# Odd tiles' maxima at other half-slots, and other half-slots for casts and expert preparation, in a fused MoE, attention, MoE kernel

## What was changed

It moves operations between half-slots; none is added or taken away. `MAXB` holds the half-slots of the maxima: two pieces of the even tile, then four of the odd one. `PREP` holds where the preparation of each expert's weights begins (the last entry: the attention's weights). `A_STEP`, `I_STEP`: steps behind the start of an attention tile or item, `ax` the cast of the attention input, `lb` and `ol` subtractions on GpSimd of the probabilities and the output. `X_FIRST`, `W_FIRST`: casts of tiles 4 to 7 and the first expert's low part, at the start.

```diff
-PREP = [-99, 0, 14, 24, 32, 44, 56, 70, 86]
+PREP = [-99, 0, 14, 24, 32, 44, 60, 70, 83]
...
-MAXB = (38, 41, 56, 57, 59, 66)
+MAXB = (38, 41, 50, 57, 59, 66)
...
-A_STEP = {'ax': 2, 'xl': 3, 'bo': 6}
+A_STEP = {'ax': 4, 'xl': 3, 'bo': 6}
...
-I_STEP = {'eb': 1, 'ea': 2, 'ma': 1, 'ec': 2, 'hb': 3, 'mc': 2, 'ha': 4, 'lb': 3, 'hc': 5, 'la': 4, 'lc': 5, 'pv': 7, 'o': 8, 'oh': 9, 'ol': 11}
+I_STEP = {'eb': 1, 'ea': 2, 'ma': 1, 'ec': 2, 'hb': 3, 'mc': 2, 'ha': 4, 'lb': 4, 'hc': 5, 'la': 4, 'lc': 5, 'pv': 7, 'o': 8, 'oh': 9, 'ol': 9}
...
-X_FIRST = {'xn': (0, 0, 0, 0), 'xh': (1, 1, 2, 3), 'xl': (1, 1, 2, 4)}
-W_FIRST = {'mx': 0, 'wt': 1, 'wr': 3, 'wb': 5, 'sc': 5, 'hi': 6, 'lo': 6}
+X_FIRST = {'xn': (0, 0, 0, 0), 'xh': (1, 1, 1, 5), 'xl': (1, 1, 2, 4)}
+W_FIRST = {'mx': 0, 'wt': 1, 'wr': 3, 'wb': 5, 'sc': 5, 'hi': 6, 'lo': 5}
```

## The program it belongs to

```python
def moe(x):                      # x: layernormed, 2048 x 256
    w = top_p_weights(softmax(x @ router_w.T), 0.9)          # 8 experts
    return sum(((silu(x @ gate_w[e].T) * (x @ up_w[e].T)) @ down_w[e].T) * w[:, e:e+1] for e in range(8))
def attn(x):                     # 16 heads of 16, 4 key heads, causal, 8 sequences of 256
    q, k, v = x @ Wq.T + bq, x @ Wk.T + bk, x @ Wv.T + bv
    q, k = rope(rms_norm(q)) * q_gain, rope(rms_norm(k))
    return softmax(mask(q @ k.T / 4)) @ v @ Wo.T + bo
x = x + 0.5 * moe(layernorm(x))
x = x + attn(layernorm(x))
x = x + 0.5 * moe(layernorm(x))
```

## Baseline

| what | value |
|---|---|
| median of the runs | 1150.31 us |
| the profiled execution: its own time | 1150.98 us |
| its span in the trace | 1149.1 us |
| PE busy | 1126.0 us (98%) |
| DVE (VectorE) busy | 812.7 us (71%) |
| POOL (GpSimd) busy | 678.1 us (59%) |
| ACT (ScalarE) busy | 577.3 us (50%) |
| L1032 DVE max over one head, x256 | 389 ns, and 139 ns to read its result |
| L1206 POOL low part of the attention input | 0.67 us |
| mean granted TensorE clock | 0.999 |

### Profiler output for the unedited kernel

How to read it: one execution, slowest core, us unless ns; L and a number is a source line. 1 busy time by engine, 2 the same in 40 slices (tenths; PEclk the granted TensorE clock), 3 DMA queues, 4 the chain that set the end, 5 groups by cost and what they waited for, 6 DMA issues and landing times.

```text
span 1149.1 us, 23095 instructions
## 1 busy us (share of the span) xinstructions
PE 1126.0 (98%) x8113; PEld 680.6 (59%) x8113; DVE 812.7 (71%) x1989; ACT 577.3 (50%) x987; POOL 678.1 (59%) x756
## 2 busy tenths in 40 slices
PE   5999999999999999999999999999999999999999
PEld 2566666655565565665665665665655666666556
DVE  7888887878688768668768668768757555554444
ACT  4545444444455555555565465465464554433332
POOL 4636343477577767768758768768656464332322
PEclk9999999999999999999999999999999999999999
DMA  5313100000000000000000000000000000000000
GB/s 184 123 56 110 56 24 1 1 1 2 1 2 2 1 2 1 1 2 2 1 2 1 2 2 2 2 20 1 3 1 1 20 1 1 1 20 1 1 1 19
DMA packets 10687, 19.40 MB, mean 17 GB/s; under 512 B 2768, under 2 KB 7376, under 8 KB 10576
## 3 DMA queue, kind: packets, MB, share of 16 engines
q1 hardware_dynamic: 10576, 17.93, 4.8%
HBM read 15.70 MB, written 2.10 MB: 15 GB/s over the span
## 4 chain that ended last, share of the span: by engine, by line
PE 92%; DVE 3%; issue 2%; POOL 2%; DMA 1%; ACT 1%; SPq 0%; DVEq 0%; POOLq 0%
PE YB L348 28%; PE G L329 28%; PE U L329 27%; PE S L510 2%; PE S L486 2%; PE S L415 1%; PE S L530 1%; PE S L461 1%; PE S L426 1%; POOL RR L1231 1%; PE S L396 1%; DVE TS L768 1%; DMA room<-in_up 1%; POOL HS L1168 0%; PE S L455 0%
## 5 line engine op out<-in xcount | busy, mean ns | idle before, releaser
L1168 POOL TENSOR_TENSOR HS<-TS,HS 128x512 f16<-128x512 f32 x256 | 298.6, 1166 | 329.8 <-ACT HS L590 328.3
L329 PE MATMUL G<-XS,W 128*128 128x512 f16 x1536 | 376.1, 381 | 2.1 <-ACT XS L624 2.1
L348 PE MATMUL YB<-W,HS 128*128 128x256 f16 x3036 | 373.4, 273 | 0.4 <-DVE X L789 0.3
L329 PE MATMUL U<-XS,W 128*128 128x512 f16 x1536 | 373.5, 379 | 0.0
L348 PEld LDWEIGHTS YB<-W,HS 128*128 128x128 f16 x3036 | 291.8, 98 | 72.2 <-issue 1.9
L768 DVE SCALAR_TENSOR_TENSOR TS<-TS,G 128x512 f32<-128x512 f32 x256 | 175.1, 684 | 216.4 <-ACT TS L583 215.8
L590 ACT ACTIVATE HS<-TS 128x512 f16<-128x512 f32 x256 | 160.8, 628 | 253.4 <-DVE TS L773 252.8
L583 ACT ACTIVATE TS<-G,TSC 128x512 f32<-128x512 f32 x256 | 175.5, 686 | 205.0 <-PE G L329 196.6
L329 PEld LDWEIGHTS U<-XS,W 128*128 128x128 f16 x1536 | 150.5, 98 | 181.9 <-issue 1.5
L329 PEld LDWEIGHTS G<-XS,W 128*128 128x128 f16 x1536 | 145.6, 98 | 133.5 <-issue 3.8
L773 DVE SCALAR_TENSOR_TENSOR TS<-TS,U 128x512 f32<-128x512 f32 x256 | 176.1, 688 | 27.4 <-DVE TS L768 0.5
(11 more groups left out here) (184 smaller groups left out, 846.5 us busy)
## 6 DMA issues: line engine op xcount, KB each, us to landing
room<-in_gate SPq DMA_DIRECT2D x4, 512.0 KB, 3.2
room<-in_up SPq DMA_DIRECT2D x4, 512.0 KB, 3.7
room<-in_down SPq DMA_DIRECT2D x4, 512.0 KB, 3.7
QKT<-in_gate SPq DMA_DIRECT2D x4, 512.0 KB, 4.6
QKT<-in_up SPq DMA_DIRECT2D x4, 512.0 KB, 3.3
QKT<-in_down SPq DMA_DIRECT2D x4, 512.0 KB, 3.9
out_y<-X SPq DMA_DIRECT2D x16, 128.0 KB, 1.8
X<-in_x SPq DMA_DIRECT2D x3, 512.0 KB, 5.8
```

What stands on the lines that cost most here:

```text
L329: mm = eng.matmul(bank[:, :], W[:, e, wl, jj, kk * I + m * P:kk * I + (m + 1) * P], flat(XS16[:, b % 2, xl, kk, :, :], 'cq'), start=q == 0 ...
L348: mm = eng.matmul(out, HS[:, j % 2, hl, kk, m * P:(m + 1) * P], W[:, e, wl, 2, kk * D:(kk + 1) * D], start=kk + hl + wl == 0, stop=kk == K ...
L1168: eng.tensor_tensor(HS[:, j % 2, 1, m, :], TS[:, k % 3, :], HS[:, j % 2, 0, m, :], ALU.subtract).then_inc(L['g_lo'].sem, 1)
```

## On the chip

Change in run time: -0.31%.

| | before | after |
|---|---|---|
| median of 7 runs, us | 1150.31 (1149.16 to 1151.62) | 1146.61 (1146.26 to 1147.44) |
| ratio, 95% interval | | 0.9969 [0.9958, 0.9979] |
| span of the profiled execution, us | 1149.1 | 1144.7 |
| PE busy, us | 1126.0 | 1126.0 |

A forecast was written before the change was run, and what follows sets the result against it. TensorE was taken to bound the kernel: 1150.3 us less 4.1 for seven gaps, other moves zero, gives 1146.2, plus 0.4 for small new waits makes 1146.6 us. The range was 1144.7 to 1150.3 us.

The forecast's parts named there:

- TensorE bounds the kernel, so only its gaps count: Mid-kernel, TensorE, busy 98% of the span, has a wait chain of matmuls end to end; only gaps on it count.
- All seven gaps before the second piece go: Before the odd tiles' maxima (L461), 280 to 900 us: all seven waits vanish, 2.1 + 2.0 = 4.1 us.
- The five gaps put down to issue are the same wait: Before L461: the 2.0 us put down to issue was counted as going along with the 2.1 us released by VectorE.
- Adjacency, and not the place, is the cause: Odd tiles' maxima: adjacent pieces share S0 and S1, emptied by VectorE; moving one to half-slot 50 should remove 4.1 us.
- Each maximum takes VectorE about 0.53 us (389 + 139 ns): VectorE emptying S0 and S1 after a piece: four max operations of about 0.53 us each.
- Half-slot 50 is free: Moved first piece: keys' copy ready in time, next user of S0 at 426.25, over 3 us later than maxima need.
- The later cast of the attention input does no harm: Before the transposes: 0.42 us cast, then GpSimd's 0.67 us subtraction, end near 424.2, still ahead of 426.25.
- The strongest way to slower: GpSimd waits for the late cast, delaying 16 tiles' transposes 0.4 us each: 1153.6 us; slower by over 0.2% given 0.08.
- The other moves are worth zero within half a microsecond: Moved preparations and two start-up steps, beside a full TensorE or where VectorE leads: zero, within half a microsecond either way.
- 0.4 us for small new waits: Allowance over the whole kernel for small new waits, raising the sum from 1146.2 to 1146.6 us.

## Review

### Why the prediction was right

The prediction was 1146.6 us, and 1146.61 was measured. **The main cause, in one sentence: in seven batches the second of two adjacent pieces of maxima, which writes the same two banks as the first, no longer makes TensorE wait for VectorE to empty them; with that one constant changed alone the kernel took 1146.36 us against 1150.23 for the kernel before, measured again beside it, and with all the other moves but not this one, 1150.87 us.** Point by point:

- *TensorE bounds the kernel, so only its gaps count.* Held. Its busy time is 1126.0 us before and after, and the profiled span fell by 4.4 us with its idle time.
- *All seven gaps before the second piece go, 2.1 + 2.0 = 4.1 us.* All seven went: none is left. The size was 0.5 us too small: counted from start to start of the matmuls they were worth 4.6 us (five of 0.47, one of 0.82, one of 1.45), since the wait list counts from modelled ends. The medians say 3.7 us with all the moves and 3.9 us with the one alone.
- *The five gaps put down to issue are the same wait.* It was assumed, and a run has shown it: with VectorE's emptying of the first piece cut from four maxima to two, the pieces left where they were, all five closed and the kernel took 1145.75 us.
- *Adjacency, and not the place, is the cause.* With the pair put together again at half-slots 50 and 51 of the changed kernel the time rose to 1160.39 us, 13.8 us over the changed kernel, though no operation was added. Of this, 10.3 us lie before the second piece.
- *Each maximum takes VectorE about 0.53 us (389 + 139 ns).* This step missed. The 389 ns are a mean over even tiles' and wider odd tiles' maxima, and the read of the result runs together with the next maximum, so the two may not be added: the four of an odd piece start 0.38 us apart and take 1.63 us in all, not 2.1. Nothing in the sum hung on it, but a slack worked out so comes out too tight by half a microsecond.
- *Half-slot 50 is free.* Held. VectorE ends at 423.51 and the next user of the banks starts at 425.42.
- *The later cast of the attention input does no harm.* Nearly. It was judged at the even tile only, where the transposes have time. At the odd one GpSimd's subtraction (L1206) ends at 380.15 and the transposes (L404) start at 380.87, 0.13 us after the small transpose ahead of them (L468) instead of the usual 0.05. GpSimd's row, then PE's, of the changed kernel:

```profile
379.48 0.67 POOL L1206 TENSOR_TENSOR XA<-XNA,XA 128x256 f16<-128x256 f32 x1
```

```profile
380.74 0.22 PE L468 MATMUL S<-ident,MMZ 128*128 128x128 f16 x1
380.87 0.38 PE L404 MATMUL S<-ident,XA 128*128 128x128 f16 x4
```

In three of six batches this adds about 0.1 us, 0.3 us in all. It is absent where only the maxima were moved, and also where all but the maxima were moved, so it takes both; that the cast is the part of the other moves that matters is argued, not shown. The strongest way to slower was this wait at 0.4 us in all 16 tiles, 6.4 us; it exists at a twentieth of that.

- *The other moves are worth zero within half a microsecond.* Held as far as can be seen: all of them without the maxima gave a ratio of 1.0006 [0.9997, 1.0015], and the start-up keeps its gaps, the longest 7.9 us before and 8.0 after. They do shift small waits: where only the maxima were moved, the scores (L486) start late in three batches, by 0.2 us in all, and the changed kernel has the 0.3 us before the transposes in their place.
- *0.4 us for small new waits.* Of the right size: from 280 to 900 us the changed kernel loses 0.4 us beside the gaps that it gains, 0.3 of it before the transposes. That the forecast met the median to a hundredth is chance: the gaps were worth 4.6 us and not 4.1, the spans of the two profiled executions differ by 4.4 and the medians by 3.7, and the runs of before alone spread over 2.5 us.

### What to carry to other kernels

On an engine that is never idle otherwise, list its few remaining gaps, find the pair of operations that each stands between, and ask whether both write the same buffer: if another engine must empty it in between, leave room for that engine's queue, its work and the hand-over, and put other work there. A gap that the profile puts down to "issue" right behind such a pair is to be compared with the end of the emptying engine's last operation before it is taken for a cost of its own. A step that is moved later must be checked at each place where it occurs, since the slack differs from place to place.

### What the runs showed of the hardware

- From the end of VectorE's last accumulator read to the start of the TensorE matmul that waits for it lay 0.63 us in all seven pairs of the kernel before, as 353.31 to 353.94, 692.38 to 693.01 and 861.40 to 862.03, and 0.63 to 0.65 in the seven with the pair at another place, as 425.88 to 426.51. In these 14 pairs it decides the label too: where TensorE's earlier matmul ends within these 0.63 us, after VectorE's end, the profile puts the gap down to issue; where TensorE had stopped sooner, down to VectorE.
- The accumulator read (0.14 us) is not added between two maxima: in the kernel before the next maximum starts together with it (352.02 and 352.02, then 352.40 and 352.40 on VectorE), and four maxima of 0.43 to 0.47 us with their four reads take 1.63 us.
